# Centring v ahead of the recurrence, and batch 0's output projection inside batch 1's turn, in an eight-core RWKV-style time mix

## The diff under test

- v is centred over each head's 16 channels before it is used: after the product with Wv, ScalarE copies v out, TensorE multiplies it by a centring matrix, and ScalarE copies it again. The first state is centred on VectorE. The matmul of the mean and the subtraction in the tail go.
- v is stored to HBM by 4 DMAs issued by ScalarE, not by 16 issued by SyncE.
- The four weight fetches are issued at steps 1, 4, 7 and 10 of the 16 units of turn 2, not all at step 1.
- ScalarE takes the root straight from PSUM with epsilon as its bias; the spread of 1/std is shared by VectorE and ScalarE.
- For batch 1, gn_w and gn_b are multiplied into the gate ahead of time; y is multiplied by it before the normalization and the bias part is added after it.
- The output projection takes plain 32-bit operands; the high and low parts of z, and the splitting of Wo, go.
- Batch 0's gate, projection, residual, layer norm, transpose and scale move from turn 3 into turn 2; the gate's tanh moves from steps 24 and 25 to 27 and 28.
- The fifth mix of batch 1 is added on VectorE, not on GpSimd.

The core of the diff:

```diff
...
+                DVE.tensor_scalar(eighth[:, :], row8[:, :], 1.0 / RS, None, ALU.mult).then_inc(*consts.inc())
+                DVE.scalar_tensor_tensor(centre[:, :].rearrange("p (j h) -> p j h", h=GH), row8[:, None, :].broadcast_to([P, RS, GH]),
+                                         -1.0 / RS, ident[:, :].rearrange("p (j h) -> p j h", h=GH), ALU.mult, ALU.add).then_inc(*consts.inc())
+                DVE.memset(eps[:, :], EPS).then_inc(*consts.inc())
...
-                    def store_v(f):
-
-                        SP.wait_ge(*v_made(2 * f + 2))
-                        for g in range(KC):
-                            for j in range(JQ):
-                                to = d["vT"][f * D + g * P:f * D + (g + 1) * P, :].rearrange("(q h j) t -> j (q h) t", q=QN, j=JQ)[j]
-                                SP.dma_start(to, vT[j * QN * GH:(j + 1) * QN * GH, g, :]).then_inc(*st_v.inc())
-
...
+                    FETCH_AT = (1, 4, 7, 10)
                     for c in TURNS:
                         for s in range(UN):
-                            if c < B and s == 5:
-                                store_v(c)
...
-                            if c == B and s == 1:
-                                SP.wait_ge(*mmp(8 * B))
-                                prefetch()
+                            if c == B and s in FETCH_AT:
+                                if s == FETCH_AT[0]:
+                                    SP.wait_ge(*mmp(8 * B))
+                                prefetch(FETCH_AT.index(s))
...
                         elif s in (8, 9):
                             c2 = s - 8
-                            PE.wait_ge(*added(NMIX * b + 1))
+                            PE.wait_ge(*mixes(b, 0))
                             PE.wait_ge(*mixed(10 * b + 5 + c2))
                             plain_T(FA[c2], wv, mf[0], c2).then_inc(*mmp.inc())
+                        elif s in (10, 12):
+                            c2 = s // 2 - 5
+                            PE.wait_ge(*v_taken(2 * b + c2 + 1))
+                            for i in range(2):
+                                ins = PE.matmul(FA[c2][:, i * T:(i + 1) * T], centre[:, :], v0T[:, 2 * c2 + i, :], start=True, stop=True)
+                            ins.then_inc(*vmm.inc())
...
@@ -1139,76 +1159,70 @@
                                             start=q == 0, stop=q == QN - 1)
                         ins.then_inc(*red.inc())
 
-                    def tail(b, s):
-
-                        c = b + 2
-                        if s == 5:
...
-                                for i in range(2):
-                                    ins = PE.matmul(FB[c2][:, i * T:(i + 1) * T], mean[:, :], yT[b % 2][:, 2 * c2 + i, :], start=True, stop=True)
-                                ins.then_inc(*meaned.inc())
...
-                        elif s == 12:
-                            PE.wait_ge(*sq(b + 1))
...
+                    def squares(b, c2):
+                        PE.wait_ge(*sq(2 * b + c2 + 1))
+                        if b:
+                            PE.wait_ge(*after.x1_made(NT * b))
+                        elif c2 == 0:
+                            PE.wait_ge(*cv(2 * B - 1))
+                            PE.wait_ge(*pv(2 * B - 1))
+                        for t in range(NT):
+                            for g in range(2 * c2, 2 * c2 + 2):
+                                ins = PE.matmul(FA[t][:, g * GH:(g + 1) * GH], sq_t[:, g, t * P:(t + 1) * P], eighth[:, :],
+                                                start=True, stop=True)
+                            ins.then_inc(*var.inc())
+                    def widen_std(b):
+                        for c2 in range(2):
+                            PE.wait_ge(*(spread_act if c2 else spread_dve)(b + 1))
+                            if b:
+                                PE.wait_ge(*after.xc(2 * (b - 1) + c2 + 1))
+                            elif c2 == 0:
+                                PE.wait_ge(*cv(2 * B))
+                                PE.wait_ge(*pv(2 * B))
+                            for i in range(2):
+                                for t in range(NT):
+                                    k = (2 * c2 + t) * 2 + i
+                                    ins = PE.matmul(FB[c2][:, i * T + t * P:i * T + (t + 1) * P], wide[:, k * P:(k + 1) * P], ident[:, :],
                                                     start=True, stop=True)
...
-                            if c >= 2:
-                                tail(c - 2, s)
-                            if 1 <= c <= B and s == 7:
+                            if c >= 2 and s in (0, 1):
+                                squares(c - 2, s)
+                            if 1 <= c <= B and s == (3 if c == B else 7):
                                 coefficients(c - 1, 1)
+                            if c >= 2 and s == 8:
+                                widen_std(c - 2)
                             if c < B:
                                 front(c, s)
                             if c + 1 < B and s == 26:
                                 start.turn(c + 1, FB, [r_made(2 * c + c2 + 1) for c2 in range(2)])
                             if c < B and s == 31:
                                 coefficients(c, 0)
-                            if c == B + 1 and s == 13:
-                                PE.wait_ge(*kv(UN * B))
-                                after.project(0, range(0, 1))
-                            if c == B + 1 and s == 18:
-                                after.project(0, range(1, NT))
-                            if c == B + 1 and s == 22:
-                                PE.wait_ge(*veps(2 * B))
-                                after.turn(0)
+                            if c == B and s in (15, 17):
+                                if s == 15:
+                                    PE.wait_ge(*z_made(1))
+                                    PE.wait_ge(*std(NT))
+                                after.project(0, FA, range(s // 2 - 7, s // 2 - 6))
+                            if c == B and s == 25:
+                                PE.wait_ge(*zn(2))
+                                after.turn(0, FB)
 
                 def act_program():
+                    def store_v(f):
+                        ACTE.wait_ge(*v_made(2 * f + 2))
+                        for j in range(JQ):
+                            to = d["vT"][f * D:(f + 1) * D, :].rearrange("(g q h j) t -> j (q h) g t", g=KC, q=QN, j=JQ)[j]
+                            ACTE.dma_start(to, vT[j * QN * GH:(j + 1) * QN * GH, :, :]).then_inc(*st_v.inc())
                     ACTE.wait_ge(*halved(2))
...
@@ -1230,11 +1244,19 @@
                         elif s in (9, 10):
                             c2 = s - 9
                             if b:
+                                ACTE.wait_ge(*vmm(2 * (b - 1) + c2 + 1))
+                            ACTE.wait_ge(*mmp(8 * b + c2 + 1))
+                            ACTE.activation(chunk2(v0T, c2), as2(FA[c2]), ACT.Copy).then_inc(*v_taken.inc())
+                        elif s in (11, 13):
+                            c2 = s // 2 - 5
+                            if b:
...
+                            ACTE.wait_ge(*vmm(2 * b + c2 + 1))
                             ACTE.activation(chunk2(vT, c2), as2(FA[c2]), ACT.Copy).then_inc(*v_made.inc())
+                            if c2 == 1:
+                                store_v(b)
...
-                        elif s in (24, 25):
-                            c2 = s - 24
+                        elif s in (27, 28):
+                            c2 = s - 27
...
                         if n == 0:
-                            ACTE.wait_ge(*ld_s0[b % 2](KC * (b // 2 + 1)))
+                            ACTE.wait_ge(*s0_made(b + 1))
...
-                    def tail(b, s):
-
-                        if s == 6:
...
+                    def square(b, c2):
+                        ACTE.wait_ge(*yev(2 * b + c2 + 1))
+                        if b:
+                            ACTE.wait_ge(*var(NT * 2 * (b - 1) + NT * (c2 + 1)))
+                        ACTE.activation(chunk2(sq_t, c2), chunk2(yT[b % 2], c2), ACT.Square).then_inc(*sq.inc())
+                    def root(b):
+                        if b:
+                            ACTE.wait_ge(*rbc(2 * b))
+                        for t in range(NT):
+                            ACTE.wait_ge(*var(2 * NT * b + NT + t + 1))
+                            ACTE.activation(s2[:, :].rearrange("p (c2 t i) -> p t c2 i", c2=2, t=NT)[:, t],
+                                            FA[t][:, 0:RH].rearrange("p (c2 i) -> p c2 i", c2=2), ACT.Sqrt, bias=eps[:, 0:1]).then_inc(*std.inc())
+                    def spread(b):
+                        ACTE.wait_ge(*inverse(b + 1))
+                        ACTE.activation(*spreading(1), ACT.Copy).then_inc(*spread_act.inc())
+                    def weigh(b):
+                        ACTE.wait_ge(*zn(2 * b + 2))
+                        zT = Z[b][:, :, :]
```

(156 more changed lines are left out.)

171 lines of the change are left out of this document (48 added, 123 removed).

## The program it belongs to

```python
w = jnp.exp(-jnp.exp(time_decay + jnp.tanh(xw @ td_w1) @ td_w2)).reshape(b, l, h, s_)
r, k, v = ...                       # (b, l, 32 heads, 16)
g = jax.nn.silu(xg @ Wg.T)
def step(s, rkvw):
    r_t, k_t, v_t, w_t = rkvw
    a = k_t[..., :, None] * v_t[..., None, :]
    out = jnp.einsum('bhi,bhij->bhj', r_t, u * a + s)
    s = a + w_t[..., :, None] * s
    return (s, out)
_, out = jax.lax.scan(step, s0, rkvw)
m = og.mean(-1, keepdims=True)      # og: out by heads, mean over a head's 16 channels j
va = ((og - m) ** 2).mean(-1, keepdims=True)
og = ((og - m) / jnp.sqrt(va + 1e-05)).reshape(b, l, e) * gn_w + gn_b
x1 = x + og * g @ Wo.T
xc = _ln(x1, ln2_w, ln2_b)          # goes on into the channel mix
```

## Baseline

| | before |
|---|---|
| median of 3 runs | 722.58 us (717.05 to 723.2) |
| profiled execution | 722.32 us |
| span of its slowest core, 6 | 720.6 us (all cores 704.2 to 720.6) |
| granted TensorE clock, mean, core 6 | 0.863 |
| busy in the span | PE 81%, PEld 64%, DVE 54%, ACT 38%, POOL 26% |
| first unit's product with k, to the barrier that ends the time mix | 249.2 to 439.9 us |

### One profiled run, no edit

How to read it: one execution, slowest core, us unless ns; L and a number is a source line. 1 busy time by engine, 2 the same in 40 slices (tenths; PEclk the granted TensorE clock), 3 DMA queues, 4 the chain that set the end, 5 groups by cost and what they waited for, 6 DMA issues and landing times. The chain is left out here.

```text
span 720.6 us, 9241 instructions; the slowest of 8 cores (704.2 to 720.6 us)
## 1 busy us (share of the span) xinstructions
PE 582.0 (81%) x3497; PEld 463.9 (64%) x3497; DVE 392.7 (54%) x756; ACT 274.4 (38%) x604; POOL 184.5 (26%) x104
## 2 busy tenths in 40 slices
PE   1798889979889968997551676977989797988997
PEld 1786667668657755675230365866868566977996
DVE  2646545423462659965975866474666455146111
ACT  3537485413212020211021262534375674357221
POOL 1000055011000026855562525450100252312000
PEclk9899989989977887898765577998899876999999
DMA  7600160008100354345695004202000900031000
GB/s 213 202 1 1 35 200 1 0 30 248 67 2 16 98 130 101 84 108 127 139 224 189 16 0 161 102 1 63 0 1 1 323 28 1 1 86 47 30 0 30
DMA packets 31532, 56.04 MB, mean 78 GB/s; under 512 B 6192, under 2 KB 10912, under 8 KB 31488
## 3 DMA queue, kind: packets, MB, share of 16 engines
q1 hardware_dynamic: 31488, 55.45, 27.1%
HBM read 53.35 MB, written 2.10 MB: 77 GB/s over the span
## 5 line engine op out<-in xcount | busy, mean ns | idle before, releaser
L974 POOL TENSOR_TENSOR weights_raw<-C_S,C_rT 128x1024 f32<-128x1024 f32 x31 | 66.3, 2139 | 66.9 <-DVE C_K L1418 66.9
L247 POOL TENSOR_TENSOR weights_lo<-weights_raw,weights_lo 128x2048 fp32r<-128x2048 f32 x6 | 27.4, 4574 | 128.7 <-ACT weights_lo L241 128.7
L1036 PE MATMUL vbank<-C_mix,weights_raw 128*128 128x256 f32 x192 | 54.5, 449 | 6.3 <-POOL C_mix L964 5.3
L1036 PEld LDWEIGHTS vbank<-C_mix,weights_raw 128*128 128x128 f32 x192 | 43.4, 231 | 17.8 <-POOL C_mix L964 5.8
L1138 PE MATMUL bank<-weights_raw,C_gather 128*32 128x256 f32 x256 | 24.6, 470 | 33.8 <-DVE C_yT L1437 19.9
L172 PE MATMUL bank<-E_sides_lo,weights_lo 128*128 128x256 f32 x312 | 45.8, 310 | 7.5 <-DVE E_sides_lo L1674 4.4
L172 PEld LDWEIGHTS bank<-E_sides_lo,weights_lo 128*128 128x128 f32 x312 | 43.5, 216 | 9.4 <-DVE E_sides_lo L1674 5.3
L1408 DVE TENSOR_TENSOR weights_raw<-weights_raw,vbank 128x1024 f32<-128x1024 f32 x32 | 38.8, 1213 | 19.4 <-DMA weights_raw<-act_vT 19.2
L1428 DVE TENSOR_TENSOR_SCAN C_S<-bank,C_K 128x512 f32<-128x512 f32 x32 | 38.8, 1213 | 14.8 <-ACT bank L1220 14.6
L605 ACT ACTIVATE A_late_raw<-A_late_raw,A_smin 128x256 f32<-128x256 f32 x64 | 32.0, 502 | 29.1 <-DVE A_smin L701 29.0
L172 PE MATMUL bank<-A_sides_lo,weights_lo 128*128 128x256 f32 (+1 forms) x216 | 37.8, 335 | 4.4 <-DVE weights_lo L253 3.3
(11 more groups left out here) (362 smaller groups left out, 1442.7 us busy)
## 6 DMA issues: line engine op xcount, KB each, us to landing
weights_raw<-act_vT SPq DMA_DIRECT2D x32, 512.0 KB
weights_raw<-in_L_xattn_fc_w SPq DMA_DIRECT2D x3, 1024.0 KB, 9.3
E_late_raw<-in_L_xattn_proj_w SPq DMA_DIRECT2D x2, 1024.0 KB, 9.2
Z_raw<-in_xT SPq DMA_DIRECT2D x2, 512.0 KB, 6.5
A_late_raw<-in_L_WqT SPq DMA_DIRECT2D x1, 1024.0 KB, 9.9
A_raw<-in_ctx SPq DMA_DIRECT2D x2, 512.0 KB, 6.6
A_late_raw<-in_L_WkT SPq DMA_DIRECT2D x1, 1024.0 KB, 11.9
A_late_raw<-in_L_WvT SPq DMA_DIRECT2D x1, 1024.0 KB, 14.6
```

The lines of the kernel that those rows point to most:

```text
L247: POOL.tensor_tensor(self.pairs[i][1], self.raws[i], self.pairs[i][0].bitcast(F32), ALU.subtract).then_inc(*self.lo.inc())
L974: engine.tensor_tensor(Vk[N % NV][:, :, :].rearrange("p j (t e) -> p j t e", e=2), Sx[N % NX][:, :, :, None].broadcast_to([P, JQ, TP, 2]), ...
L1036: ins = PE.matmul(bank[:, c * T:(c + 1) * T], w[:, k, m * P:(m + 1) * P], xT[:, k, :], start=k == 0, stop=k == KC - 1)
```

## Forecast, written ahead of the run

VectorE's stream of about 3 us per unit and its waits bound the kernel to the barrier, then batch 1's serial tail. Terms summed to -17.5 us, with some 2 us more from the clock: 703 us, range 692 to 714.

## Measured

The edit saved 3.5% of the run time.

| | before | changed |
|---|---|---|
| median of 4 runs | 722.89 us (717.05 to 725.24) | 704.22 us (695.36 to 746.1) |
| ratio of undisturbed runs | | 0.9646, 95% interval 0.9545 to 0.9747 |
| profiled execution | 722.32 us | 695.36 us |
| span of its slowest core | 720.6 us (core 6) | 693.6 us (core 4) |
| all cores' spans | 704.2 to 720.6 | 681.7 to 693.6 |

By the ratio the kernel is 3.5% faster, about 25 us. Two of the four runs of the changed kernel had cores at a lower clock (746.1 and 710.8 us); the ratio leaves them out, the median doesn't.

What follows compares the result with a forecast made beforehand.

Steps and rivals of the forecast that it cites:

- Spreading the four weight fetches: In the recurrence: issuing the fetches apart shortens VectorE's longest wait, 11.9 us for a unit's v; about 10 us less.
- The moved tanh: In the recurrence: ScalarE's decays no longer stand behind the gate's tanh, a 7.2 us wait; about 4 us less.
- The last stretch: From last y to barrier, 28.5 us before: 15 to 16 us without batch 0 and with less arithmetic; 13 us less.
- Batch 0's chain in VectorE's stream: In batch 1's recurrence: batch 0's norm, residual, spread copies and the state's centring add about 6 us to VectorE.
- Centring v and the store of v: Batch 0's front and batch 1's first v: two copies, four matmuls added, fewer store DMAs return part; 2 us net more.
- the 5.3 us wait: VectorE's wait before the change, taken as the way to the first v of batch 1, which centring v lengthens.
- The plain projection: Output projection in the tail: 7.1 us; for batch 1, 1.5 us more than the split one.
- The clock: Whole kernel: shorter idle stretches keep the granted clock from falling as low; some 2 us less.
- The strongest rival: Batch 0's chain in turn 2's lists stalls handovers four times by 5 to 7 us: about 729 us; slower, chance 0.04.

## Looking back

### Why the prediction was right, and where it was not

The prediction was 703 us, range 692 to 714, by a sum of -17.5 us and 2 us for the clock. Measured were 704.2 us as a median and a ratio of 0.9646 (0.9545 to 0.9747), about 25 us less than before. Direction and range held; the sum was too small. That the median lies within 2 us of the forecast is luck: the two lowest of its four runs took 695.4 and 697.6 us.

Two stretches are spoken of here: the recurrence, from the first unit's product with k to the last y, and the last stretch, from there to the channel mix's first operation. Medians over the eight cores, before and changed: the first product with k came at 249.4 and 247.3 us, the recurrence took 157.9 and 149.2, the last stretch 28.2 and 14.1, all that follows 280.3 and 279.6.

**The main cause of the outcome** is that VectorE's stream through the recurrence no longer stops for work that others' in-order lists hold up. Its idle time there fell from 33.6 to 15.6 us, while its work grew from 124.3 to 133.5 us. The waits for v fell from 14.3 to 3.1 us, those for the decays from 13.7 to 0.1, and a new one for a small column from HBM took 5.9 us of that back (1.6 to 7.5). With batch 0's projection, residual and norm taken out of the recurrence again it was 141.3 us, so all else in the change shortened it by 16.6 us. The second cause is the shorter serial arithmetic behind the last y, 5.7 us. The last stretch shrank by 14.1 us, but 8.4 of them are batch 0's work, which came back in the recurrence at 4.4 to 7.9 us.

One part of the changed kernel was undone at a time: the recurrence grew by 11.4 us with the four weight fetches issued together, by 4.8 us with v's stores back on SyncE as 16 DMAs, and by 3.6 us with the gate's tanh back ahead of the decays, 19.8 us in all. Less the 4.2 us by which VectorE's work grew apart from batch 0's chain (124.3 to 128.5 us), that is close to the 16.6. The agreement is no proof: the kernels ran on three chips, and such prices need not add up, as the fetches were worth 11.4 us in the changed kernel and 4.2 in the kernel before. What the fifth mix brought by moving from GpSimd to VectorE is not in the sum.

Point by point:

- **Spreading the four weight fetches, -10 us.** Right in size in the changed kernel: with them issued together again its recurrence took 160.6 and not 149.2 us. Spaced alone in the kernel before, they shortened the recurrence by 4.2 us and the kernel by a ratio of 0.9872 (0.9793 to 0.9951). The mechanism was told as a load of v that stands behind four fetches. The trace adds where it is held: SyncE needed 5.9 to 9.0 us to issue the third fetch on four cores and 0.5 to 1.5 on the others, and the wait was 8.3 to 12.2 and 3.1 to 4.7 us.
- **The moved tanh, -4 us.** Right in size: with it put back the recurrence was 3.6 us longer, 3.26 us of it at batch 1's first scan. At batch 0's first units the wait for the decays (5.9 us) was only replaced by one for a 2 KB column from HBM (7.4 us). The prediction gave no term to the fifth mix that moved from GpSimd to VectorE. Before, TensorE's product for that tanh waited 5.3 us for the mix and then took 6.45 us at a granted clock of 0.57; in the changed kernel there was no wait and the product took 3.72 us at 1.00. With the tanh put back but the mix left on VectorE, about 4 of the 7.2 us that the scan had waited stayed away. With v's stores back on SyncE, VectorE's wait for v just ahead of the mix was back and TensorE still did not wait for the mix on any core. So these 4 us point to the mix's new engine, which was not tested alone.
- **The last stretch, -13 us.** 28.2 to 14.1 us, against the 15 to 16 that were forecast. With batch 0's chain (its projection, residual, norm, transpose and scale) put back alone it was 22.5 us, so 8.4 us are the move and 5.7 us the rebuilt arithmetic of batch 1.
- **Batch 0's chain in VectorE's stream, +6 us.** 7.9 us in one comparison, across two chips, and 4.4 in a second on one chip, so the size was right; VectorE's work in the recurrence differs by 5.0 us (128.5 to 133.5). Making batch 0's projection and norm ahead therefore cancels in good part: 8.4 to 9.4 us out of the last stretch, 4.4 to 7.9 us into the recurrence, 0.8 to 4.6 us won.
- **Centring v and the store of v, +2 us net.** This is the step that failed. The prediction took the 5.3 us wait as the way to batch 1's first v, which centring would lengthen and fewer stores partly shorten. It was a late unit of batch 0 whose load stood in SyncE's list behind batch 1's 16 stores (7.3 us to issue) and behind the wait for the v that they store. In the changed kernel, where ScalarE issues 4 stores in 1.8 us, that wait is gone; with 16 stores on SyncE again it was back at 3.5 to 5.9 us, and the recurrence 4.8 us longer. Number and issuer of the stores changed together, so their shares are open. The two centring products took 2.2 us of TensorE in batch 0's front (records of 1.03 and 1.13 us), and ScalarE's decays began at 233.3 and not 231.3 us. What centring costs by itself was not isolated. The first product with k nevertheless came 2.0 us earlier in the median; from 205 us to there the granted clock was 0.83 to 0.88 over the cores, against 0.77 to 0.85 before. These 2 us are not put down to the change: on another chip the changed kernel had 0.68 to 0.88 there and its first product at 244.3 to 258.6 us.
- **The plain projection, +1.5 us.** From the start of batch 1's projection to the next product 8.1 us passed (410.45 to 418.58), where the split one took 7.8 (440.00 to 447.77): 0.4 us more, at clocks that the two do not share.
- **The clock, -2 us.** In the recurrence it was 0.81 and not 0.76 on the slowest cores. What that is worth can't be separated from the shorter idle time.

The strongest rival, that the chain woven into the in-order lists would stall the handovers of units four times by 5 to 7 us, did not happen: VectorE's idle time in the recurrence was 15.6 us with batch 0's chain in it and 12.8 without, and in batch 1's part of the changed kernel no single wait was longer than 2.5 us on any core.

The Trainium skill, page "DMA: Bandwidth & Descriptors", section "Issuing engines are not separate DMA queues", says that DMAs of different issuing engines run on the same 16 DMA engines and that several issuers only save the time to initiate them. In this case 16 stores held SyncE's list for 7.3 us and four held ScalarE's for 1.8 us. No run here separates the issuer from the number.

### What to carry to other kernels

When an engine waits for a load, look at when the load was issued and what stands ahead of it in the issuer's list, not only at when it landed: 16 stores and four large fetches on the list that feeds the inner loop cost 5 and 11 us here. Work moved out of a serial tail into a loop that is bound by one engine comes back there: here 4.4 to 7.9 us of the 8.4 to 9.4 saved. And a wait that is removed may be the cover of the next one, as the wait for the decays (5.9 us) was for that for the column (7.4 us), so count only their difference.

### What the runs showed of the hardware

- The issue of a 1 MB DMA on SyncE took 0.5 us as the first or second of a row of fetches. As the third of four in a row behind loads of v it took 0.5 to 1.5 us on four cores of one execution of the kernel before and 5.9 to 9.0 on the other four, and 8.9 to 11.6 us on all cores of the changed kernel with its fetches together. The wait that follows went with it (3.4 us where the issue took 0.5, 11.9 where it took 8.7).
- A DMA of 2 KB landed 17.2 us after its issue when loads of 512 KB stood before and behind it on the same queue (column 0 of the next batch, issued at 242.4, waited for until 259.7 us). The Trainium skill, page "DMA: Bandwidth & Descriptors", section "Queues, rings and completion order", says that each SDMA engine consumes a ring's descriptors in order; the 17.2 us agree with that.
- The application of the norm, one operation on VectorE over 128x512 twice, took 1.00 us with GpSimd idle and 2.80 us in the recurrence, beside a product of GpSimd of 2.13 us that began 0.06 us earlier.
- The same 16 matmuls of TensorE took 6.45 us behind an idle stretch of 5.30 us, at a granted clock of 0.57, and 3.72 us at 1.00 where they followed other matmuls.
